# Rounded last out products, logits ahead of the normalization, and the gate rows' floors in other places

### Which function is being tuned?

```python
mod = (silu(c) @ wmod).reshape(4, 6, 1, -1)
sa, ca, ga, sb, cb, gb = (mod[:, i] for i in range(6))
ga = (2 * (ga >= 0) - 1) * maximum(abs(ga), 0.25)     # gb likewise
h = layernorm(x) * (1 + ca) + sa
x = x + ga * mamba(h)          # (ys + D * xc) * silu(z), then @ out_proj_w.T
h = layernorm(x) * (1 + cb) + sb
x = x + gb * mixing(h)
# mixing: logits = rmsnorm(h) @ W.T + base (24 a token); softmax of 4 + 4;
#   50 rounds of Sinkhorn on the 4 x 4 rest (tau 0.1);
#   out_i = sum_j H_res[i, j] * h_j + (sum_j h_j * pre_j) @ W_branch * post_i
```

### What does the change do?

- The out products of tiles 12 to 15 are done in three fp32r passes (high x high, high x low, low x high) in place of one fp32 product. ScalarE makes the high parts of weights and z, GpSimd the low parts of the weights, VectorE those of z. Weights 12 and 13 go to places of their own, loaded from step 50 and split in steps 55 to 59.
- Logits: the centered rows times (1 + cb) are turned and multiplied with the weights, scaled by the standard deviation afterwards, and W s (the shift row times the weights) is added; W s is made on TensorE in steps 41 and 43. Part 6 of the modulation moves from step 43 to 45.
- ScalarE takes the variance's sum of squares; VectorE's order of the tail is another.
- ga: ScalarE makes |ga| and its sign when it copies the row, and VectorE applies the floor after the last gate. gb: the five GpSimd instructions stand after the balancing's first requests.

```diff
-PART_STEPS = (20, 24, 28, 32, 36, 40, 43, 46)
+PART_STEPS = (20, 24, 28, 32, 36, 40, 45, 46)
-WARM = (4, 12)
+WARM = (0, 12)
+SHIFT_STEPS = (41, 43)
+SIDE_OUT = (12, 13)
+SIDE_STEPS = (55, 58)
-FLOOR_STEPS = (54, 56, 58, 60, 62)
...
-    return ... + [("out", kt, 0) for kt in range(KD)]
+    return ... + [("out", kt, 0) for kt in range(KD) if kt not in SIDE_OUT]
... sync
+                if step == (NG - 1) * N + 2:
+                    sp.wait_ge(s["gate_read"], GK * MT * (NG - 2))
+                    for i, kt in enumerate(SIDE_OUT):
+                        if i:
+                            sp.wait_ge(s["side_in"], 16 * i)
+                        sp.dma_start(side_w[i], w_out[kt]).then_inc(s["side_in"], 16)
... tensor
                 elif MOD_BANKS[m]:
-                    pe.wait_ge(s["z_ev"], KD)
+                    pe.wait_ge(s["sb_ev"], 2)
+            def shift_columns():
+                for k in range(KH):
+                    mm = pe.matmul(sb_ps[0][:, k:k + 1], rows[0:1, 1, k * P:(k + 1) * P], corner[0:1, 0:1], start=True, stop=True)
+            def shift_logits():
+                for k in range(KH):
+                    mm = pe.matmul(sb_ps[1], sb_cols[:, k:k + 1].to_broadcast([P, P]), wlg[:, k, :], start=(k == 0), stop=(k == KH - 1))
             for tt in range(MT):
                 project_out(KD - GK - 1, [tt])
+            for tt in range(MT):
+                pe.wait_ge(s["z_high"], tt + 1)
                 for half in range(2):
-                    for kt in range(KD - GK, KD):
-                        project_out(kt, [tt], [half])
+                    for kt in last:
+                        if tt == 0 and half == 0:
+                            pe.wait_ge(s["wo_split"], kt - last[0] + 1)
+                        for w in out_parts(kt):
+                            pe.matmul(ps[2 * tt + half][:], z_parts[0][:, kt - last[0], tt * P:(tt + 1) * P], w[:, halves], ...)
+                    if half == 0:
+                        pe.wait_ge(s["z_low"], tt + 1)
+                    for kt in last:
+                        mm = pe.matmul(ps[2 * tt + half][:], z_parts[1][:, kt - last[0], tt * P:(tt + 1) * P], out_parts(kt)[0][:, halves], ...)
...
-                pe.wait_ge(s["h2_done"], tt + 1)
                 for j in range(2):
+                    pe.wait_ge(s["t_done"], 2 * tt + j + 1)
... scalar
+                if m < 2:
+                    act.activation(rows[:, 0, half], ps[MOD_BANKS[m]][:], ACT.Abs)
+                    own.link(act.activation(ga_sign[:, half], ps[MOD_BANKS[m]][:], ACT.Sign))
+                    act.activation(ga_sign[:, half], ga_sign[:, half], ACT.Sign, scale=2.0, bias=1.0).then_inc(s["mod_ev"], 1)
+            for kt in range(SIDE_OUT[-1] + 1, KD):
+                high_out_w(kt)
+            for tt in range(MT):
+                act.wait_ge(s["gate_done"], MT * (NG - 1) + tt + 1)
+                act.activation(z_parts[0][...], zgroup(NG - 1)[...], ACT.Copy).then_inc(s["z_high"], 1)
             for tt in range(MT):
+                variance_sum(tt)
+                first_rstd(tt)
+                copy_turned(tt)
+            for tt in range(MT):
+                second_squares(tt)
... gpsimd
-                if step in FLOOR_STEPS:
-                    floor_row(0, signs[0], FLOOR_STEPS.index(step), "ga_ready")
+                if step - 1 in SIDE_STEPS:
+                    low_out_w(SIDE_OUT[SIDE_STEPS.index(step - 1)])
-            for part in range(5):
-                floor_row(3, signs[1], part, "gb_ready")
+            for kt in range(SIDE_OUT[-1] + 1, KD):
+                low_out_w(kt)
             pool.wait_ge(s["h2_done"], MT)
             pool.wait_ge(s["ask"], BALANCE_ASK)
+            for part in range(5):
+                floor_row(3, gb_sign, part, "gb_ready")
... vector
+                dve.tensor_tensor(z_parts[1][...], zgroup(NG - 1)[...], z_parts[0][...].bitcast(F32), ALU.subtract)
+            dve.scalar_tensor_tensor(rows[:, 0], rows[:, 0], G_MIN, ga_sign, ALU.max, ALU.mult).then_inc(s["ga_ready"], 1)
+            take_x1(0, 0)       # product with ga, residual and row sum, without bn_stats
+            take_x1(0, 1)
+            center(0)           # mean; (x1 - mean) * (1 + cb), in halves
+            take_x1(1, 0)
+            variance(0)
+            take_x1(1, 1)
+            center(1)
+            variance(1)
+            normalize(0)        # Newton round, then h2 = h2 * rstd + sb
+            normalize(1)
+            take_logits(0)      # logits * rstd + W s
+            take_logits(1)
```

More of the change, by code:

```diff
@@ L117, in weight_order @@
     order = [what[1:] for what in sorted(order)]
-    return [("x", kt, 0) for kt in range(KD)] + [("z", kt, 0) for kt in range(Z_FIRST)] + order + [("out", kt, 0) for kt in range(KD)]
+    return [("x", kt, 0) for kt in range(KD)] + [("z", kt, 0) for kt in range(Z_FIRST)] + order + [("out", kt, 0) for kt in range(KD) if kt not in SIDE_OUT]
 def last_use(kind, i, quarter):
@@ L157, in build @@
             pairs += [part(f"w_parts{HEAD + i}", [P, 2, H]) for i in range(EXTRA)]
+        with ExitStack() as last:
+            places = {}
+            at = 0
+            for name, start, tiles in (("z_high", 4, 2), ("low_12", 38, 2), ("high_12", 40, 2), ("low_13", 42, 2), ("high_13", 44, 2),
+                                       ("high_14", 60, 2), ("high_15", 62, 2), ("z_low", 74, 2), ("w_low", 76, 2 * WR)):
+                if start > at:
+                    last.enter_context(nc.sbuf_tensor(f"before_{name}", [P, start - at, T], F32R))
+                places[name] = last.enter_context(nc.sbuf_tensor(name, [P, tiles, T], F32R))
+                at = start + tiles
         u_sb = sb("u_sb", [P, UR, T])
@@ L204, in build @@
             pre_diag pre_turned pre_ev branch_mm y_scaled x1_done mix_diag mix_mm out_ready out_st ccb_done
-            act_own pool_own dve_own corner_done dt_read parts_ready part_copied sum_mm near_end hc_ready acc_done y_copied w_high w_split hT_high hT_split""".split()
+            act_own pool_own dve_own corner_done dt_read parts_ready part_copied sum_mm near_end hc_ready acc_done y_copied mean_ready t_done side_in wo_high wo_split z_high z_low sb_mm sb_ev w_high w_split hT_high hT_split""".split()
         s = {n: ctx.enter_context(nc.semaphore(n)) for n in names}
@@ L213, in build @@
         junk = tmp[:, 4:6].rearrange("p a t -> p (a t)")
-        signs = [xc_sb[:, 2 * i:2 * i + 2].rearrange("p a t -> p (a t)") for i in range(2)]
+        ga_sign, gb_sign = (t.rearrange("p a t -> p (a t)") for t in (xc_sb[:, 0:2], u_sb[:, 6:8]))
+        side_w = [xc_sb[:, 4 * i + 2:4 * i + 4].rearrange("p a t -> p (a t)") for i in range(2)]
+        z_parts = [places[n][:].rearrange("p a (b t) -> p (a b) t", t=TM) for n in ("z_high", "z_low")]
         cacc = [tmp[:, i] for i in range(2)]
@@ L221, in build @@
         wbr = xc_sb[:, 12:14, 0:C]
+        sb_cols, w_sb = modc[:, 0], st[:, 2:4].rearrange("p q a b -> p (q a b)")
+        sb_ps = [ps[1][:, NL * i:NL * i + n] for i, n in enumerate((KH, NL))]
         def vslot(i):
@@ L243, in w_slot, with out_w, out_parts, out_w_in @@
             return wslot(W_AT[kind, at, quarter])
+        def out_w(kt):
+            return side_w[kt - SIDE_OUT[0]] if kt in SIDE_OUT else w_slot("out", kt)
+        def out_parts(kt):
+            if kt in SIDE_OUT:
+                low = places[f"low_{kt}"][:]
+            else:
+                slot = W_AT["out", kt, 0] % WR
+                low = places["w_low"][:, 2 * slot:2 * slot + 2]
+            return places[f"high_{kt}"][:].rearrange("p a t -> p (a t)"), low.rearrange("p a t -> p (a t)")
+        def out_w_in(kt):
+            return (s["side_in"], 16 * (kt - SIDE_OUT[0] + 1)) if kt in SIDE_OUT else w_slot_in("out", kt)
         def w_parts(kt):
@@ L253, in build @@
         h2 = hT[:, 4:8].rearrange("p (q a) t -> p q (a t)", q=MT)
-        h2T = dt_sb[:, 8:12].rearrange("p a (b t) -> p (a b) t", t=TM)
+        h2T = hring[:, 2:6].rearrange("p a (b t) -> p (a b) t", t=TM)
         prod = dt_sb[:, 12:14]
@@ L568, in mod_sum @@
                 pe.matmul(ps[MOD_BANKS[m]][:], corner[:], mod_parts[:, m % 2], start=True, stop=True).then_inc(s["sum_mm"], 1)
+            def shift_columns():
+                pe.wait_ge(s["z_ev"], KD)
+                pe.wait_ge(s["mod_ev"], 4)
+                for k in range(KH):
+                    mm = pe.matmul(sb_ps[0][:, k:k + 1], rows[0:1, 1, k * P:(k + 1) * P], corner[0:1, 0:1], start=True, stop=True)
+                mm.then_inc(s["sb_mm"], 1)
+            def shift_logits():
+                pe.wait_ge(s["sb_ev"], 1)
+                pe.wait_ge(s["ffn_in"], 16 * 2)
+                for k in range(KH):
+                    mm = pe.matmul(sb_ps[1], sb_cols[:, k:k + 1].to_broadcast([P, P]), wlg[:, k, :], start=(k == 0), stop=(k == KH - 1))
+                mm.then_inc(s["sb_mm"], 1)
             def project_out(kt, tiles, halves=(0, 1)):
@@ L583, in project_out @@
```

(128 more changed lines are left out.)

### What does the profiler show before the change?

How to read it: one execution, slowest core, us unless ns; L and a number is a source line. 1 busy time by engine, 2 the same in 40 slices (tenths; PEclk the granted TensorE clock), 3 DMA queues, 4 the chain that set the end, 5 groups by cost and what they waited for, 6 DMA issues and landing times. The chain is left out here.

```text
span 617.3 us, 6641 instructions; the slowest of 8 cores (610.0 to 617.3 us)
## 1 busy us (share of the span) xinstructions
PE 476.0 (77%) x1934; PEld 297.3 (48%) x1934; DVE 506.7 (82%) x1129; ACT 344.2 (56%) x566; POOL 407.1 (66%) x179
## 2 busy tenths in 40 slices
PE   2489999999799797997799896787668999440026
PEld 0267777775466455554555553334334444340015
DVE  4689764342989698998898999999987998599997
ACT  2313322226789889889789798798653431330003
POOL 0546633102999787897799897999999990097000
PEclk9999999997799798999799998999988999775559
DMA  7999432202422222246345776456124430000001
GB/s 204 327 312 280 145 104 70 68 1 53 153 86 99 72 87 69 86 126 209 142 130 190 218 263 172 169 176 185 36 51 129 148 133 0 1 2 1 1 1 69
DMA packets 25384, 73.50 MB, mean 119 GB/s; under 512 B 4019, under 2 KB 4659, under 8 KB 24260
## 3 DMA queue, kind: packets, MB, share of 16 engines
q1 hardware_dynamic: 25348, 73.07, 37.8%
HBM read 71.98 MB, written 1.08 MB: 118 GB/s over the span
## 5 line engine op out<-in xcount | busy, mean ns | idle before, releaser
L956 POOL TENSOR_TENSOR vy<-u_sb,bbc 128x1024 f32<-128x1024 f32 x128 | 301.3, 2385 | 66.5 <-DVE u_sb L1083 38.3
L1093 DVE TENSOR_TENSOR_SCAN hring<-bank_pair,vy 128x512 f32<-128x512 f32 x256 | 292.5, 1202 | 22.3 <-issue 9.1
L797 ACT ACTIVATE bank_pair<-dt_sb,alog 128x512 f32<-128x512 f32 x256 | 176.3, 689 | 59.2 <-DVE hring L1093 57.5
L514 PE MATMUL bank<-tmp,idn 128*128 128x512 f32 x220 | 109.5, 622 | 2.9 <-DVE zth L1110 2.2
L500 PE MATMUL bank<-idn,hring 128*128 128x128 f32 x512 | 73.9, 291 | 47.2 <-DVE hring L1093 47.1
L407 PE MATMUL bank<-hT_part,w_parts 128*128 128x512 f32 x384 | 97.9, 409 | 6.4 <-POOL hT_part L915 5.3
L500 PEld LDWEIGHTS bank<-idn,hring 128*128 128x128 f32 x512 | 60.9, 148 | 83.7 <-DVE hring L1093 78.0
L407 PEld LDWEIGHTS bank<-hT_part,w_parts 128*128 128x128 f32 x384 | 72.4, 191 | 29.1 <-POOL hT_part L915 7.3
L773 ACT ACTIVATE tmp<-bank,ccm 128x512 f32<-128x512 f32 x110 | 74.2, 675 | 4.4 <-PE bank L500 4.4
L908 POOL TENSOR_TENSOR w_parts<-wring,w_parts 128x1024 fp32r<-128x1024 f32 x16 | 38.6, 2420 | 50.0 <-DVE w_parts L1027 28.7
L583 PE MATMUL bank<-wring,z_sb 128*128 128x512 f32 x128 | 59.3, 611 | 2.7 <-DMA wring<-in_w_out 2.7
(11 more groups left out here) (156 smaller groups left out, 514.0 us busy)
## 6 DMA issues: line engine op xcount, KB each, us to landing
wring<-in_w_in SPq DMA_DIRECT2D x32, 512.0 KB, 4.7
wring<-in_w_mod SPq DMA_DIRECT2D x32, 512.0 KB, 6.3
bbc<-b_rows SPq DMA_DIRECT2D x63, 256.0 KB, 3.8
dt_sb<-in_w_mod_cols SPq DMA_DIRECT2D x8, 1024.0 KB, 16.1
wring<-in_w_out SPq DMA_DIRECT2D x16, 512.0 KB, 4.8
vy<-in_x SPq DMA_DIRECT2D x4, 512.0 KB, 7.5
u_sb<-in_x SPq DMA_DIRECT2D x1, 1024.0 KB, 11.7
z_sb<-in_x_proj SPq DMA_DIRECT2D x1, 768.0 KB, 16.6
```

Of the source, the lines that this page charges most:

```text
L514: pe.matmul(ps[2 + tt][:], idn[:], weighed(step, tt), start=(n == 0), stop=(n == N - 1 or step == PE_SUMS - 1)).then_inc(s["acc_done"], 1)
L797: act.activation(ps[6 + i % 2][:], dt_sb[:, kt, :], ACT.Exp, scale=alog[:, kt, n:n + 1]).then_inc(s["da_ready"], 1)
L956: pool.tensor_tensor(vy[:, i % VR:i % VR + 2], u_sb[:, kt % UR:kt % UR + 2], b, ALU.mult).then_inc(s["v_ready"], 1)
L1093: dve.tensor_tensor_scan(hring[:, i % HR], ps[6 + i % 2][:], vslot(i), 0.0, ALU.mult, ALU.add).then_inc(s["scan_done"], 1)
```

### How fast was the old version?

| what | before |
|---|---|
| median of 3 runs | 621.36 us (615.23 to 662.12) |
| profiled execution, its own time | 619.03 us |
| its span (slowest of 8 cores) | 617.3 us (610.0 to 617.3) |
| busy PE / DVE / ACT / POOL | 476.0 / 506.7 / 344.2 / 407.1 us |
| last state turned; first request of the balancing | 504 us; 533 us |

### What did the forecast say?

The prediction took the order of the work, not one engine's share, as the bound; 1.6 + 0.7 + 0.5, near 3 us, off undisturbed executions near 618.5 gave 615.5 us, between 610 and 622 us.

### Did it help?

The kernel now needs 0.68% more time.

| what | before | after |
|---|---|---|
| median | 617.09 us (20 runs) | 620.7 us (20 runs, 618.72 to 649.64) |
| ratio to before | | 1.0068, 95% interval 1.0044 to 1.0091 |
| profiled execution, its span | 617.3 us | 618.7 us |
| first to last scan, median of the cores | 344.4 us | 353.6 us |
| last scan to the end, median of the cores | 116.2 us | 111.5 us |

What follows compares the result with a forecast made beforehand.

Steps and rivals of the forecast that it cites:

- The last out products in three rounded passes: Products of row tiles 12 to 15 on TensorE: 13.9 us become 12.2 us, so 1.6 us less.
- The splits: Work on ScalarE and GpSimd, claimed ready before TensorE has ended row tile 11, at about 509 us.
- Logits ahead of the normalization: Last product to the balancing's first request: about 9.1 us for 9.8, 0.7 us less, as logits skip the normalized rows.
- The floors taken out of the loop: Scan loop: GpSimd loses five 2.7 us passes, perhaps 1 us gained; ScalarE's new copies and signs take half back.
- The second gate row's floor beside the balancing: In the balancing, where GpSimd has some 40 us idle: the floor was to cost nothing.
- Part 6 of the modulation two steps later: Scan loop, strongest way to a slower kernel: TensorE could stand for a 6.3 us landing, scans behind it, kernel 623 us.

### Why was the prediction wrong?

The main cause: two places in the scan loop where an in-order queue waits, worth 6.4 us (step 48, a late load) and 3.8 us (step 42, a copy), ate a tail that became 4.7 us shorter. The kernel was forecast 3 us faster (615.5 us) and came out 0.7% slower (620.7 us against 617.09). That 620.7 us still lies within the 610 to 622 us of the forecast is luck: some 8.2 us were won (tail 4.7, floors 3.5), more than the 3 us of the forecast, and some 12.7 us lost (6.4, 3.8 and about 2.5 in steps 24 to 28), where it had 0.5.

- **The last out products in three rounded passes, 1.6 us less by the forecast.** Right in mechanism, small in size: 2.8 us. A pass was taken at 0.255 us from the in-projection, whose busy time is spread over a stretch with other work in it; back to back, two passes start 0.23 us apart (514.80 and 515.03), as 298 of the in-projection's 383 distances do. 48 passes take 11 us instead of 13.9. The splits were ready in time, as forecast. One gain was in no term: before, on five of the eight cores, TensorE waited 0.3 to 0.55 us ahead of these products for VectorE's product of z with the gate, which ran beside a floor pass of GpSimd; in the kernel after no floor pass stands there. The Trainium skill says in "FP8 and Floating Point Precision", section "TensorE Precision Notes", that true FP32 takes four passes through the array; the trace comes near it, with 0.866 us for a full product against 0.23 us for a rounded pass, 3.8 times.
- **Logits ahead of the normalization, 0.7 us less by the forecast.** It was 1.4 us: from the last product to the first request 8.4 us instead of 9.8. The forecast counted the two normalized tiles one behind the other after the second tile's statistics; in fact VectorE does the first tile's Newton round while ScalarE makes the second tile's root.
- **The floors taken out of the loop, 1 us less, and half of it lost to ScalarE's new work.** Net it was about 1 us instead of 0.5, from two terms that were both too small. The floors' five GpSimd passes gave some 3.5 us back: the loop's lag fell from 12.6 us after step 52 to 9.1 us after step 59, nearly all of it in steps 53, 55 and 59. In the kernel before with nothing but part 6 moved these steps stayed long, so it is the change's work there that counts; the floors' passes are the only GpSimd work that it takes out of the loop, and no run took out them alone. ScalarE's three instructions in place of one for each half of the gate row stand in steps 24 and 28, which became 0.8 and 1.4 us longer; the loop had gathered 2.5 us by step 41. The kernel with only part 6 moved doesn't have it (9.29 and 4.82 us), the kernels without W s do (10.10 and 5.97 us); that the three instructions cause it is read from the place alone, no run undid them.
- **The second gate row's floor beside the balancing costs nothing.** Right: from the first request of the balancing to the end the cores took 84.5 us before and 84.6 us after (medians).
- **W s: in no term of the sum.** This is the first step that failed. The added work was 1.94 and 1.86 us of TensorE and two copies of 0.18 us on ScalarE, and it was not priced. But the first copy was put ahead of the next decay, in the step where TensorE is still behind after the silu, and ScalarE stood 3.71 us; on the three cores where TensorE's clock was back earlier it stood 2.51 us. With W s left out the step took 4.46 us as before the change, and the kernel 617.65 us.
- **Part 6 of the modulation two steps later: named, priced and not believed.** This is the step that decided. The prediction named this wait as the way to the other side, with a landing of 6.3 us and 623 us for the kernel, and left it out of the sum. The profile before showed that it had to come: the last loads of part 7 go out when part 6 ends, 13 us passed between that and part 7 before the change, and the move takes two steps, some 10 us, out of these 13; what was left was 2.8 us, against 6.3 to 9.8 us on the several cores from the issue of those loads to the start of part 7. The low clock behind the stop came on top, some 2.2 us by an estimate from the slowest core. The ring of states was no cushion either: ScalarE weighs the previous step's states ahead of the next decay, so TensorE has less than one step of slack. The kernel before with this one constant changed took 624.18 us against 617.38, its step 48 10.67 us instead of 4.48.

The Trainium skill says in "PSUM — Partial Sum Buffer", section "Engine vs sequencer instructions", that the queues of ScalarE, VectorE and GpSimd are strict FIFO. Both waits agree with it: ScalarE stood 3.71 us for a copy of 0.18 us and 8.19 us for a weighing, each with a decay behind it that needed nothing from TensorE.

With both waits undone (W s left out, part 6 back) the kernel took 609.0 us, ratio 0.9885 (0.9831 to 0.994): the rest of the change is worth 1.1%. Complete, with W s one step earlier and part 6 back, it took 611.91 us, ratio 0.996 (0.9909 to 1.001).

### What carries over to other kernels?

When a reader of a ring buffer is moved, look at who is waiting for its slots: the distance that counts is from the end of the old reader to the start of the next use, less the landing, and it must be worked out before the move is called harmless. An instruction added to an in-order queue is priced by when its input is there at that place, not by its own duration; put it in a step where the producer is ahead. And compare the two profiles step by step over all cores (start of the same instruction in each pass of the loop): here a difference of 4 us turned out as six terms with known places, and where a median hides two kinds of cores (7.07 and 8.27 us for one step), the single cores say why.

### What did the runs show of the hardware?

- A stop of TensorE costs more than its length. On the slowest core it did nothing for 7.1 us, the granted clock fell to 1.2 GHz, and the next 5.6 us ran at 0.51 of full speed: part 7 took 3.64 us for 1.92 and the turned states 1.95 us for 1.09, in the run with only part 6 moved too (3.64 and 1.97 us).
- Small fp32 products are dear for what they do: eight of one element by one took 1.94 us, 16 instructions at 0.12 us each, as much as 16 of a modulation part with 512 columns (1.92 us).
- In the profile before, VectorE's product of z with the gate, 0.69 us elsewhere, took 2.78 us at 508.22 on core 6 while GpSimd had a floor pass (508.10 to 510.44); with no floor pass beside it in the kernel after, it took 0.69 us. TensorE didn't wait for it there, but on cores 0, 2, 4, 5 and 7 the product took 1.2 to 1.5 us and TensorE waited for it. Why the two get in each other's way wasn't tried. Core 5:

```profile
500.74 2.77 POOL L937 TENSOR_SCALAR dt_sb<-dt_sb 128x1024 f32<-128x1024 f32 x1
500.81 1.52 DVE L1130 TENSOR_TENSOR z_sb<-zth,z_sb 128x512 f32<-128x512 f32 x1
...
502.47 15.69 PE L583 MATMUL bank<-wring,z_sb 128*128 128x512 f32 x36 [0.55 <-DVE z_sb L1130]
```
